# A graph layer with an adjacency product and two normalisations: the last group of 512 adjacency rows transposed by DMA instead of by TensorE

## The chip, the cores and the metric

The kernel runs on one core of a Trainium2 chip. The metric is the device time of one launch in microseconds (us), the median of three runs. TensorE does the matrix products, VectorE (DVE in the rows) and ScalarE (ACT) the elementwise work, GpSimd (POOL) small elementwise work and some DMA issues, SyncE (SP) issues most DMAs. Each engine runs its own instructions in order; between engines, and from DMAs, semaphores order the work.

## The reference, cut to what matters

```
w_norm = (weight - mean(weight)) / std(weight)
weight_q = quant(w_norm)                    # levels -7..7
xq = round(min(input / act_alpha, 1) * 15)
support = relu(xq @ weight_q * scales)
q = round(min(support / act_alpha2, 1) * 15)
x1 = layernorm(x + (adj @ q) * scales)

B = 0.5 * (adj + adj.T) + I                 # adjacency, made symmetric
dinv = rowsum(B) ** -0.5
y = adj @ (dinv * B * dinv) @ x1            # as called: Coefficient2 = A = adj
out = layernorm(x1 + y)
```

adj is 2048 x 2048 in float32, x is 2048 x 512. Every product with adj is done with adj split in two float16 parts, high and low, so that the sum has nearly float32 accuracy.

## The kernel before, in words

The product adj @ q contracts over the columns of adj, and TensorE wants the contracted index on the partitions. So the kernel keeps adj transposed in SBUF: `at_hi` and `at_lo`, each 16 blocks of 128 partitions by 2048, float16. They are made in four groups S = 0..3 of 512 rows (J = 4 row blocks of 128, NB = 16 column blocks k):

1. SyncE loads the group's rows as they lie into `nat`, eight loads of 512 KB (four row blocks j, two halves h; `load_nat`, L223). VectorE takes the largest magnitude of each half row (`row_max`, L674), `largest` and `scales` (L680, L687) make one power-of-two scale for the group; in between TensorE spreads the value over the partitions with a product with ones (`spread`, L946, L951).
2. TensorE transposes 128 x 128 squares into one PSUM bank for each k (`turn`, L981, four transposes at L994). ScalarE scales them into `at_hi` and sums each partition on the way (`at_high`, L455, L460: the column sums of adj), VectorE makes the rest, `at_lo` (`at_low`, L706, L709). The row sums of adj come from another pass of ScalarE over `nat` (`sum_rows`, L446, L452).
3. TensorE multiplies: `times_q(m, k)` (L1016) adds two products, high and low, to row block m. For group S = 1..3 the function `group` (L1050) walks m = 4S+j, j = 0..3, and k = 0..15, 64 steps in all, and puts the transposes of group S+1 between steps by a list of step numbers written by hand (L1068, L1069); the spread of the next group goes with its k = 2. In group 2 the spread of group 3 stands at step 17. Group 3 has no transposes between its steps.

As each row block m is done, VectorE adds x and takes the moments (`moments`, L713: L729, L732, L734), GpSimd forms the reciprocal deviation (`rstd`, L377), ScalarE writes the normalised block in float32 and as float16 `z` (`x1_out`, L475), GpSimd makes the low half (`z_low`) and stores both (`store`, L399). SyncE loads x for it (`load_x`), and loads `z` back later (`load_z`) into the space of `nat`.

The second part starts with `times_z(n)` (L1072, L1091), n = 0..31: a product with pairs of blocks of B. A pair is made by `load_pair` (SyncE), `add(n)` (VectorE, L741, L745: adj plus its transpose), `b_high(n)` (ScalarE, L486, L504) and `b_low(n)` (VectorE, L756, L761). B needs dinv, so the first pair waits for the whole degree: row sums (L867), column sums of four groups (`degree_term`, L772), L877, L878, a power on GpSimd (L410), L883 and L885. `b_high(0)` also waits until every stored `z` block of 0..11 has left the buffer `bb` that it shares with B. GpSimd does `rstd(11)` before the power (L406 to L412). Pair 2 of B waits on ScalarE behind x1_out(14), pair 3 behind x1_out(15) (L589 to L592). After `times_z` follows `times_u`, the product adj @ u (L1104, L1114), and the last normalisation.

At the start the weight is quantised and the input x is clipped and rounded (`clip_x`, `levels`) before TensorE transposes it (`turn_x`, L954) and multiplies with the weight (`times_w`, L964). GpSimd clips blocks 2, 3, 5, 7 and so on and the third weight block (L341, L362), VectorE clips the others (L622). `keep_warm(n)` (L930) gives TensorE n transposes of no use. The four scalar parameters are loaded by ScalarE behind two of the four weight loads (L513 to L517), and a product with ones spreads them (L939).

Of the kernel before, what the change touches and what calls it, by code (L numbers as in the profile page):

```python
# [7 lines left out]
F16 = mybir.dt.float16  # L8
U8 = mybir.dt.uint8
I32 = mybir.dt.int32  # L10
ALU = mybir.AluOpType
# [15 lines left out]
def build(nc, x, adj, sf, weight, wgt_alpha, act_alpha, act_alpha2, out):  # L27
# [21 lines left out]
    with ExitStack() as ctx:  # L49
# [55 lines left out]

        xr = at_hi[:, :, N // 2:N].bitcast(F32)
# [33 lines left out]
        w_level_pool = sem("w_level_pool")  # L140
        wi_done = sem("wi_done")
        x_clip = sem("x_clip")
        x_clip_pool = sem("x_clip_pool")
# [18 lines left out]
        rs_done = sem("rs_done")  # L162
        x2_ready = sem("x2_ready")
# [51 lines left out]
        def _(sp):  # L215
            for c in range(FC // 2):
                sp.dma_start(wr[:, c, :], w_v[:, c, :]).then_inc(ld_w[c], 16)
# [19 lines left out]
            def load_z(k):  # L237
                sp.wait_ge(tb_ready, NS * NB)
                sp.wait_ge(rs_done, NS * 2 * J)
                sp.wait_ge(st_z[k % 2], 16 * (k // 2) + 16)  # L240
                sp.dma_start(z[:, k, :, :], z_d[k]).then_inc(ld_z[k], 16)

            def load_pair(n):
# [3 lines left out]
                else:  # L247
                    sp.wait_ge(s1_ready, NB)
# [17 lines left out]

            load_half(1, 0)
# [8 lines left out]
            load_pair(0)  # L276
            load_pair(1)
# [6 lines left out]
            for m in range(9, NZD + 1):  # L284
                load_x(m)
# [35 lines left out]
        def _(pool):  # L321
# [15 lines left out]
            def clips(b):  # L337

                return b > 1 and (b == 2 or b % 2 == 1)

            def clip_x(b):  # L341

                for g, (first, n) in enumerate(LOADS):
                    if first <= b < first + n:
                        pool.wait_ge(ld_x[g], 16)
                pool.wait_ge(par_step, 2)
                nc.gpsimd.tensor_scalar(xr[:, b, :], xr[:, b, :], pinv[:, ALPHA_A:ALPHA_A + 1], 1.0, ALU.mult,  # L347
                                        ALU.min).then_inc(x_clip_pool, 1)

            def levels(b):  # L350

                if clips(b):
                    pool.wait_ge(x_clip_pool, sum(clips(i) for i in range(b + 1)))
                else:
                    pool.wait_ge(x_clip, sum(not clips(i) for i in range(b + 1)))
# [5 lines left out]
            pool.wait_ge(w_top, 3)  # L361
            nc.gpsimd.tensor_scalar(wr[:, 2, :], wr[:, 2, :], -BITS_W, MAGIC, ALU.max, ALU.add).then_inc(w_level_pool, 1)  # L362
            levels(2)
            clip_x(3)
            levels(3)
            clip_x(5)
            levels(4)
            levels(5)
# [52 lines left out]
        def _(act):  # L421
# [16 lines left out]
            def weight_int(c):  # L438

                if c == 2:  # L440
                    act.wait_ge(w_level_pool, 1)
                else:
                    act.wait_ge(w_level, min(c, 2) + 1)
# [18 lines left out]

            def normalise(m):
# [11 lines left out]
            def x1_out(m):  # L475
# [3 lines left out]
                if m >= NZD:  # L479
                    act.wait_ge(tb_ready, NS * NB)  # L480
# [32 lines left out]
            for c in range(FC // 2, FC):  # L513
                act.dma_start(wr[:, c, :], w_v[:, c, :]).then_inc(ld_w[c], 16)
# [33 lines left out]
            at_high(1, 0, 1, 2, 3, 4, 5, 6, 7)  # L548
            x1_out(0)
            at_high(1, 8, 9, 10, 11)  # L550
            x1_out(1)
            at_high(1, 12, 13, 14, 15)

            for j in range(J):
                sum_rows(2, j, 0)
            x1_out(2)
            for j in range(J):
                sum_rows(2, j, 1)
            at_high(2, 0, 1, 2, 3, 4, 5)
            x1_out(3)  # L560
            at_high(2, 6, 7, 8)
            x1_out(4)
            at_high(2, 9, 10, 11, 12)
            x1_out(5)
            at_high(2, 13, 14, 15)

# [591 lines left out]
```

## Time and profile before

| | us |
|---|---|
| median of 3 runs | 540.2 (539.57 to 540.57) |
| the profiled execution, its own time | 538.71 |
| its span, first to last instruction | 536.9 |
| TensorE busy | 520.3 (97%) |
| VectorE, ScalarE, GpSimd busy | 313.3, 195.6, 113.9 |
| mean granted clock of TensorE | 0.994 |

The profile is one execution, and its rows give starts in us from the first instruction. PE is TensorE's matmuls, PEld its weight loads, which overlap. A wait names the instruction that came last before the engine went on. Stages in the trace before: the first product from 16.1 to 59 us, group 0 from 59 to 98.6, group 1 to 134.9, group 2 to 172.75, group 3 to 200.34, `times_z` to 366.1, `times_u` to 532.0.

### The profile page before, as it was taken

How to read it: one execution, taken by the hardware profiler on the slowest of the kernel's cores; microseconds unless marked ns; L12 is line 12 of the kernel's file. 1: busy time of each engine (PE TensorE's matmuls, PEld its weight loads, DVE VectorE, ACT ScalarE, POOL GpSimd, SP SyncE). 2: the span in 40 equal slices, each digit the busy share in tenths (PEclk: the TensorE clock that was granted, in tenths of full speed). 3: DMA queues.
4: the chain of work that ended last, by engine and by line, in shares of the span. 5: the costliest groups of instructions: out<-in, count | busy, mean ns of one | idle time of the engine just before them, and what ended most of it. 6: DMA issues, size and time to landing. Idle time of an engine off the chain costs nothing.

```text
span 536.9 us, 6704 instructions
## 1 busy us (share of the span) xinstructions
PE 520.3 (97%) x2603; PEld 273.3 (51%) x2603; DVE 313.3 (58%) x466; ACT 195.6 (36%) x361; POOL 113.9 (21%) x194
## 2 busy tenths in 40 slices
PE   6899999999899999999999999999999999999996
PEld 6687756556465444444444444444444444444444
DVE  5698687786995684889888978852022211121122
ACT  3488786876875234224324223311011010001000
POOL 3997101425335745000000000000011010010001
PEclk8999999999999999999999999999999999999999
DMA  8900272948724652432332323203012112112111
GB/s 321 382 2 2 78 275 62 372 155 284 244 100 152 242 176 79 137 106 91 118 101 96 116 81 117 97 21 118 0 59 100 39 40 78 40 39 72 47 40 39
DMA packets 27239, 63.34 MB, mean 118 GB/s; under 512 B 2632, under 2 KB 2888, under 8 KB 27080
## 3 DMA queue, kind: packets, MB, share of 16 engines
q1 hardware_dynamic: 24528, 54.93, 29.9%
q0 software_dynamic: 2240, 7.34, 3.5%
q10 hardware_dynamic: 440, 0.66, 0.3%
q8 instruction: 20, 0.33, 0.2%
q14 instruction: 11, 0.09, 0.0%
HBM read 50.33 MB, written 11.53 MB: 115 GB/s over the span
## 4 chain that ended last, share of the span: by engine, by line
PE 87%; DVE 4%; POOL 3%; DMA 3%; issue 1%; ACT 1%; ACTq 0%; SPq 0%; POOLq 0%; DVEq 0%
PE ps L1114 31%; PE ps L1091 31%; PE ps L1021 16%; PE ps L977 5%; PE ps L994 4%; DMA nat<-in_adj_dram 2%; DVE rmax L677 2%; POOL at_hi L347 1%; PE ps L960 1%; DMA par<-in_L_gnn_act_alpha_dram 1%; POOL at_hi L356 1%; DVE at_lo L709 0%; POOL at_lo L362 0%; DVE lnb L729 0%; ACT bb L483 0%
## 5 line engine op out<-in xcount | busy, mean ns | idle before, releaser
L1091 PE MATMUL ps<-nat,bb 128*128 128x512 f16 x768 | 165.9, 379 | 0.0
L1091 PEld LDWEIGHTS ps<-nat,bb 128*128 128x128 f16 x768 | 75.1, 98 | 90.6
L729 DVE SCALAR_TENSOR_TENSOR lnb<-ps,c,lnb 128x512 f32<-128x512 f32 x31 | 23.1, 747 | 132.3 <-PE ps L1114 130.2
L1021 PE MATMUL ps<-q_u,at_hi 128*128 128x512 f16 x256 | 97.0, 379 | 0.0
L1021 PE MATMUL ps<-q_u,at_lo 128*128 128x512 f16 x256 | 97.0, 379 | 0.0
L472 ACT ACTIVATE x1t<-lnb,rv 128x512 f32<-128x512 f32 x31 | 25.2, 811 | 177.2 <-POOL rv L389 177.2
L504 ACT ACTIVATE bb<-sa,dk 128x512 f16<-128x512 f32 x64 | 44.2, 717 | 102.7 <-DVE sa L745 70.8
L1114 PE MATMUL ps<-q_u,at_hi 128*128 128x512 f16 (+2 forms) x272 | 76.7, 366 | 0.0
L1114 PE MATMUL ps<-nat,at_hi 128*128 128x512 f16 (+2 forms) x272 | 76.7, 366 | 0.0
L761 DVE SCALAR_TENSOR_TENSOR bb<-sa,dk,bb 128x512 f16<-128x512 f32 x64 | 47.3, 764 | 31.0 <-ACT bb L504 30.9
L382 POOL TENSOR_TENSOR rv<-mv,cst 128x1 f32<-128x1 f32 x15 | 2.8, 189 | 292.3 <-DVE mv L734 292.3
L709 DVE SCALAR_TENSOR_TENSOR at_lo<-ps,s_a,at_hi 128x512 f16<-128x512 f32 x64 | 44.9, 746 | 16.9 <-ACT at_hi L460 16.7
L460 ACT ACTIVATE at_hi<-ps,s_a 128x512 f16<-128x512 f32 x64 | 43.2, 681 | 17.6 <-PE ps L994 9.9
L1114 PE MATMUL ps<-q_u,at_lo 128*128 128x512 f16 (+2 forms) x136 | 49.5, 366 | 0.0
L1114 PE MATMUL ps<-nat,at_lo 128*128 128x512 f16 (+2 forms) x136 | 49.5, 366 | 0.0
L741 DVE SCALAR_TENSOR_TENSOR sa<-at_hi,inv_a,sa 128x1024 f32<-128x1024 f16 x32 | 41.2, 1289 | 2.2 <-DMA sa<-in_adj_dram 2.2
L745 DVE SCALAR_TENSOR_TENSOR sa<-at_lo,inv_a,sa 128x1024 f32<-128x1024 f16 x32 | 41.2, 1287 | 1.1
L1114 PEld LDWEIGHTS ps<-q_u,at_hi 128*128 128x128 f16 x272 | 26.3, 98 | 29.6
L1114 PEld LDWEIGHTS ps<-nat,at_hi 128*128 128x128 f16 x272 | 26.3, 98 | 29.3
L1021 PEld LDWEIGHTS ps<-q_u,at_lo 128*128 128x128 f16 x256 | 25.0, 98 | 25.5
L1021 PEld LDWEIGHTS ps<-q_u,at_hi 128*128 128x128 f16 x256 | 25.0, 98 | 25.0
L677 DVE TENSOR_REDUCE rmax<-nat 128x1 f32<-128x1024 f32 x32 | 37.2, 1207 | 0.2 <-DMA nat<-in_adj_dram 0.2
(107 smaller groups left out, 497.5 us busy)
## 6 DMA issues: line engine op xcount, KB each, us to landing
nat<-in_adj_dram SPq DMA_DIRECT2D x32, 512.0 KB, 8.9
sa<-in_adj_dram SPq DMA_DIRECT2D x32, 512.0 KB, 3.6
lnb<-in_x_dram SPq DMA_DIRECT2D x16, 256.0 KB, 3.6
x_scratch<-x1t POOLq DMA_DIRECT2D x16, 256.0 KB, 2.8
lnb<-x_scratch SPq DMA_DIRECT2D x16, 256.0 KB, 2.7
out_dram<-x1t SPq DMA_DIRECT2D x15, 256.0 KB, 2.1
at_hi<-in_x_dram SPq DMA_DIRECT2D x3, 1024.0 KB, 13.6
z_scratch<-bb POOLq DMA_DIRECT2D x12, 256.0 KB, 5.8
```

What stands on the lines that cost most here:

```text
L460: nc.scalar.activation(at_hi[:, k, S * F:(S + 1) * F], ps[:, TB + k % 4, :], ACT.Copy, scale=s_a[:, S:S + 1], accum_out=colsum[:, k, S:S + ...
L472: nc.scalar.activation(x1t[:, i, :], ts[:, i, :], ACT.Identity, scale=rv[:, i, 1:2], bias=rv[:, i, 2:3]).then_inc(ln_out, 1)
L504: nc.scalar.activation(bb[:, n % 2, 0, kk, :], sa[:, n % 2, kk, :], ACT.Copy, scale=dk[:, k:k + 1]).then_inc(bh_done, 1)
L677: nc.vector.tensor_reduce(rmax[:, h * J + j:h * J + j + 1], nat[:, j, h * (N // 2):(h + 1) * (N // 2)], AX.X, ALU.max, apply_absolute_valu ...
L709: nc.vector.scalar_tensor_tensor(out=at_lo[:, k, S * F:(S + 1) * F], in0=ps[:, TB + k % 4, :], scalar=s_a[:, S:S + 1], in1=at_hi[:, k, S * ...
L741: nc.vector.scalar_tensor_tensor(out=v, in0=at_hi[:, 2 * p:2 * p + 2, G * F:(G + 1) * F], scalar=inv_a[:, G:G + 1], in1=v, op0=ALU.mult, o ...
L745: nc.vector.scalar_tensor_tensor(out=v, in0=at_lo[:, 2 * p:2 * p + 2, G * F:(G + 1) * F], scalar=inv_a[:, G:G + 1], in1=v, op0=ALU.mult, o ...
L761: nc.vector.scalar_tensor_tensor(out=bb[:, n % 2, 1, kk, :], in0=sa[:, n % 2, kk, :], scalar=dk[:, k:k + 1], in1=bb[:, n % 2, 0, kk, :], o ...
L977: mm = nc.tensor.matmul(ps[:, b % 2, :], xit[:, b % 4, t, c * P:(c + 1) * P], wi[:, c, :], start=(c + t == 0), stop=(c == FC - 1 and t == 1))
L1021: mm = nc.tensor.matmul(ps[:, m % J, :], a[:, k, m * P:(m + 1) * P], q_sb[:, k, :], start=(k == 0 and a is at_hi), stop=(k == NB - 1 and a ...
L1091: mm = nc.tensor.matmul(ps[:, u_bank(i), :], bb[:, n % 2, a, kk, j * P:(j + 1) * P], z[:, k, t, :], start=(k == 0 and a + t == 0), stop=(k ...
L1114: mm = nc.tensor.matmul(out, a[:, k, b * P:(b + 1) * P], u[:, t, c], start=(k == order[0] and a is at_hi and t == 0), stop=(k == order[-1] ...
```

## The change

- Group 3 is no longer transposed by TensorE. ScalarE scales `nat` as it lies into a high part `sa_h` (four buffers in the space of `sa`) with the row sums on the way, eight instructions of 128 x 1024 (`last_high`); VectorE makes the low part in place in `nat` (`last_low`, eight); SyncE issues 16 transposing DMAs of 256 KB, from these into `at_hi` and `at_lo` (`transpose_last`). The column sums of group 3 then come from 16 instructions of VectorE over the finished blocks (`last_columns`).
- `times_q` of group 3 waits for the four transposes of its row block alone. The pair loads 0 and 1 move behind the transposes. The spread of group 3 goes from step 17 to step 28 of group 2, the transposes of group 2 go one or two steps later in group 1.
- VectorE does all clips, two blocks at a time from block 2, and the third weight block; the parameters are loaded first, ahead of the weight, whose four loads all go to SyncE; the counts of `keep_warm` change from 17 and 15 to 12, 17, 4 and 12.
- `x1_out` and `moments` of blocks 0 to 5 move behind the splits of their group, moments(10) moves ahead of the column sums; moments(11) stays behind L878.

```diff
@@ SyncE
-            for c in range(FC // 2):
+            for c in range(FC):
                 sp.dma_start(wr[:, c, :], w_v[:, c, :]).then_inc(ld_w[c], 16)
...
+            def transpose_last(n):
+
+                j, h = n // 2, n % 2
+                k, c = slice(h * H, (h + 1) * H), slice((NZD + j) * P, (NZD + j + 1) * P)
+                sp.wait_ge(nh_done, n + 1)
+                sp.dma_start_transpose(at_hi[:, k, c], sa_h[:, n % J, :]).then_inc(tr_hi[n], 16)
+                sp.wait_ge(nl_done, n + 1)
+                sp.dma_start_transpose(at_lo[:, k, c], nat_l[:, j, h, 0, :]).then_inc(tr_lo[n], 16)
...
-            load_pair(0)
-            load_pair(1)
...
-            for m in range(9, NZD + 1):
-                load_x(m)
+            for n in range(H):
+                transpose_last(n)
+                if n % 2 == 1:
+                    load_x(9 + n // 2)
+            load_pair(0)
+            load_pair(1)
@@ GpSimd
-            levels(0)
-            levels(1)
-            clip_x(2)
...
+            for b in range(6):
+                levels(b)
             for b in range(NB):
-                if b + 6 < NB and clips(b + 6):
-                    clip_x(b + 6)
@@ ScalarE
+            def last_high(*ns):
+
+                for n in ns:
+                    j, h = n // 2, n % 2
+                    act.wait_ge(sc_done, NS)
+                    act.wait_ge(ld_nat[j][h], 16 * NS)
+                    if n >= J:
+                        act.wait_ge(tr_hi[n - J], 16)
+                        act.wait_ge(nl_done, n - J + 1)
+                    nc.scalar.activation(sa_h[:, n % J, :], nat[:, j, h * (N // 2):(h + 1) * (N // 2)], ACT.Copy,
+                                         scale=s_a[:, NS - 1:NS], accum_out=rowsum[:, NZD + j, h:h + 1]).then_inc(nh_done, 1)
...
-            for c in range(FC // 2, FC):
-                act.dma_start(wr[:, c, :], w_v[:, c, :]).then_inc(ld_w[c], 16)
...
-            for j in range(J):
-                sum_rows(3, j, 0)
-            sum_rows(3, 0, 1)
-            sum_rows(3, 1, 1)
+
             x1_out(6)
-            sum_rows(3, 2, 1)
-            sum_rows(3, 3, 1)
-            at_high(3, 0, 1, 2, 3, 4, 5, 6)
+            last_high(0, 1, 2, 3, 4, 5)
             x1_out(7)
-            at_high(3, 7, 8, 9, 10)
+            last_high(6, 7)
             x1_out(8)
-            at_high(3, 11, 12, 13, 14)
             x1_out(9)
-            at_high(3, 15)
             x1_out(10)
@@ VectorE
+                if c == FC // 2:
+                    dve.wait_ge(par_all, 1)
...
+                v = xr[:, b:b + blocks, :]
+                nc.vector.tensor_scalar(v, v, pinv[:, ALPHA_A:ALPHA_A + 1], 1.0, ALU.mult,
+                                        ALU.min).then_inc(x_clip, blocks)
...
+            def last_low(*ns):
+
+                for n in ns:
+                    j, h = n // 2, n % 2
+                    dve.wait_ge(nh_done, n + 1)
+                    nc.vector.scalar_tensor_tensor(out=nat_l[:, j, h, 0, :], in0=nat[:, j, h * (N // 2):(h + 1) * (N // 2)],
+                                                   scalar=s_a[:, NS - 1:NS], in1=sa_h[:, n % J, :], op0=ALU.mult,
+                                                   op1=ALU.subtract).then_inc(nl_done, 1)
+
+            def last_columns(*ks):
+
+                for k in ks:
+                    if k == 0:
+                        for s in range(2 * J):
+                            dve.wait_ge(tr_hi[s], 16)
+                            dve.wait_ge(tr_lo[s], 16)
+                    else:
+                        dve.wait_ge(cs_done, k)
+                    nc.vector.tensor_tensor_reduce(bb[:, 1, 0, 0, :], at_hi[:, k, (NS - 1) * F:], at_lo[:, k, (NS - 1) * F:],
+                                                   1.0, 0.0, ALU.add, ALU.add, colsum[:, k, NS - 1:NS]).then_inc(cs_done, 1)
...
-            at_low(3, 0, 1)
+            last_low(0, 1)
             moments(7)
-            at_low(3, 2)
+            last_low(2, 3)
+            moments(8)
...
+            last_low(7)
...
+            moments(10)
...
             for S in range(NS - 1):
-                at_low(3, 12 + S)
+                last_columns(S)
                 degree_term(S)
-            at_low(3, 15)
+            last_columns(*range(NS - 1, NB))
+            dve.wait_ge(cs_done, NB)
             degree_term(NS - 1)
-            moments(10)
@@ TensorE
-            keep_warm(17)
+            keep_warm(12)
...
+            keep_warm(17)
             pe.wait_ge(w_mom, 1)
...
+                        if S == NS - 1 and k == 0:
+                            for n in range(2 * j, 2 * j + 2):
+                                pe.wait_ge(tr_hi[n], 16)
+                                pe.wait_ge(tr_lo[n], 16)
+                        elif S < NS - 1 and j == 0:
                             pe.wait_ge(at_done, S * NB + k + 1)
                         times_q(S * J + j, k)
...
-            group(1, places([20, 23, 27, 30, 33, 35, 38, 40, 42, 45, 47, 49, 51, 53, 55, 57]))
-            group(2, places([9, 12, 17, 20, 23, 26, 28, 31, 33, 36, 38, 41, 43, 46, 48, 51]))
+            group(1, places([20, 24, 29, 32, 35, 37, 40, 42, 44, 46, 48, 50, 52, 54, 56, 58]))
+            group(2, {(1, 12): 0})
```

## Rows read from the trace of the kernel before

**Rows 1.** The page: busy time of the engines, and the chain by engine.
```profile
PE 520.3 (97%) x2603; PEld 273.3 (51%) x2603; DVE 313.3 (58%) x466; ACT 195.6 (36%) x361; POOL 113.9 (21%) x194
...
PE 87%; DVE 4%; POOL 3%; DMA 3%; issue 1%; ACT 1%; ACTq 0%; SPq 0%; POOLq 0%; DVEq 0%
```

**Rows 2.** Windows, busy us: groups 2, 3, first B blocks; PE, PEld, DVE, ACT, POOL.
```profile
134.93:172.75 37.82, 35.31 (x196) 20.37 (x195) 30.32 (x60) 27.04 (x59) 14.71 (x29) 1.00 0.44 155
172.75:200.34 27.59, 27.59 (x129) 12.51 (x128) 20.14 (x28) 7.30 (x12) 15.82 (x18) 1.00 0.66 226
200.34:215.90 15.56, 15.56 (x73) 7.06 (x72) 7.83 (x12) 6.23 (x10) 7.19 (x12) 1.00 0.25 85
```

**Rows 3.** Waits: engine, line, waited for, us in total, times, longest.
```profile
PE ps L951 <- DVE at_lo L685: 3.7, 2, 2.5
...
PE ps L960 <- POOL at_hi L356: 2.4, 2, 1.3
```

**Rows 4.** Groups of instructions by form: busy us, mean ns, idle before.
```profile
L761 DVE SCALAR_TENSOR_TENSOR bb<-sa,dk,bb 128x512 f16<-128x512 f32 x64 | 47.3, 764 | 31.0 <-ACT bb L504 30.9
...
L709 DVE SCALAR_TENSOR_TENSOR at_lo<-ps,s_a,at_hi 128x512 f16<-128x512 f32 x64 | 44.9, 746 | 16.9 <-ACT at_hi L460 16.7
...
L741 DVE SCALAR_TENSOR_TENSOR sa<-at_hi,inv_a,sa 128x1024 f32<-128x1024 f16 x32 | 41.2, 1289 | 2.2 <-DMA sa<-in_adj_dram 2.2
...
L452 ACT ACTIVATE dump<-nat 128x1024 uint8<-128x1024 f32 x32 | 33.7, 1054 | 1.7
...
L347 POOL TENSOR_SCALAR at_hi<-at_hi,pinv 128x512 f32<-128x512 f32 x8 | 16.3, 2038 | 0.8
...
L627 DVE TENSOR_SCALAR at_hi<-at_hi,pinv 128x512 f32<-128x512 f32 x8 | 5.7, 711 | 0.0
```

**Rows 5.** The chain of waits in order of time: start us, us, what.
```profile
145.80 0.41 DVE at_lo L685
...
146.26 0.49 PE ps L951 x2
...
148.04 0.44 PE ps L994 x4
```

**Rows 6.** Timeline, VectorE, GpSimd and ScalarE, up to the fourth pair of B blocks.
```profile
147.49 0.16 DVE L698 RECIPROCAL s_a<-inv_a 128x1 f32<-128x1 f32 x1
...
169.10 0.74 DVE L729 SCALAR_TENSOR_TENSOR lnb<-ps,c,lnb 128x512 f32<-128x512 f32 x1
...
170.71 0.14 DVE L877 TENSOR_SCALAR deg<-deg 128x16 f32<-128x16 f32 x1
...
172.84 0.75 DVE L729 SCALAR_TENSOR_TENSOR lnb<-ps,c,lnb 128x512 f32<-128x512 f32 x1 [1.79 <-PE ps L1021]
...
176.16 1.26 POOL L384 TENSOR_SCALAR rv<-mv 128x1 f32<-128x1 f32 x1
...
186.63 2.56 ACT L504 ACTIVATE bb<-sa,dk 128x512 f16<-128x512 f32 x4 [5.85 <-DMA z_scratch<-bb]
...
187.38 2.74 DVE L761 SCALAR_TENSOR_TENSOR bb<-sa,dk,bb 128x512 f16<-128x512 f32 x4 [3.60 <-ACT bb L504]
...
213.39 1.86 DVE L761 SCALAR_TENSOR_TENSOR bb<-sa,dk,bb 128x512 f16<-128x512 f32 x2 [3.49 <-ACT bb L504]
```

**Rows 7.** The page: DMA issues, KB each, median us to landing.
```profile
nat<-in_adj_dram SPq DMA_DIRECT2D x32, 512.0 KB, 8.9
...
lnb<-in_x_dram SPq DMA_DIRECT2D x16, 256.0 KB, 3.6
...
out_dram<-x1t SPq DMA_DIRECT2D x15, 256.0 KB, 2.1
```

**Rows 8.** Timeline of the first 23 us.
```profile
7.55 0.36 PE L939 MATMUL ps<-par,at_lo 128*128 128x4 f32 x2 [2.25 <-DMA par<-in_L_gnn_act_alpha_dram]
...
10.65 0.21 DVE L662 TENSOR_SCALAR wst<-wst,pinv 128x1 f32<-128x1 f32 x1 [0.45 <-POOL wst L335]
...
22.94 0.66 PE L960 MATMUL ps<-ident,at_hi 128*128 128x128 f32 x4 [1.30 <-POOL at_hi L356]
```

More of the change, by code:

```diff
@@ L162, in build @@
         rs_done = sem("rs_done")
+        nh_done = sem("nh_done")
+        nl_done = sem("nl_done")
+        tr_hi = [sem(f"tr_hi{s}") for s in range(2 * J)]
+        tr_lo = [sem(f"tr_lo{s}") for s in range(2 * J)]
+        rs_scaled = sem("rs_scaled")
+        cs_done = sem("cs_done")
         x2_ready = sem("x2_ready")
@@ L247, in load_pair @@
                 else:
-                    sp.wait_ge(s1_ready, NB)
+                    for s in range(2 * J):
+                        if s % J // 2 == n:
+                            sp.wait_ge(tr_hi[s], 16)
+                    sp.wait_ge(nl_done, 2 * J)
                 G, p = n // H, n % H
@@ L335, in _ @@
             nc.gpsimd.tensor_tensor(wst[:, 6:7], wst[:, 5:6], nhalf[:, 0:1], ALU.pow).then_inc(w_tot, 1)
[L337 to L348, printed above, removed]
             def levels(b):
[L352 to L355, printed above, removed]
+                pool.wait_ge(x_clip, b + 1)
                 nc.gpsimd.tensor_scalar(xr[:, b, :], xr[:, b, :], BITS_A, MAGIC, ALU.mult, ALU.add).then_inc(x_int, 1)
-            levels(0)
-            levels(1)
-            clip_x(2)
[L361 to L368, printed above, removed]
+            for b in range(6):
+                levels(b)
             for b in range(NB):
-                if b + 6 < NB and clips(b + 6):
-                    clip_x(b + 6)
                 pool.wait_ge(clip_done, b + 1)
@@ L438, in weight_int @@
             def weight_int(c):
[L440 to L443, printed above, removed]
+                act.wait_ge(w_level, c + 1)
                 nc.scalar.activation(wi[:, c, :], wr[:, c, :], ACT.Copy, bias=-MAGIC).then_inc(wi_done, 1)
@@ L479, in x1_out @@
                 if m >= NZD:
-                    act.wait_ge(tb_ready, NS * NB)
+                    for s in range(2 * J):
+                        act.wait_ge(tr_lo[s], 16)
                 elif m >= 2:
@@ L711, in at_low @@
                                                    op0=ALU.mult, op1=ALU.subtract).then_inc(at_done, 1)
+            def last_low(*ns):
[8 more added lines that the diff above has]
+                    if k == 0:
+                        for s in range(2 * J):
+                            dve.wait_ge(tr_hi[s], 16)
[4 more added lines that the diff above has]
+                                                   1.0, 0.0, ALU.add, ALU.add, colsum[:, k, NS - 1:NS]).then_inc(cs_done, 1)
             def moments(m):
@@ L816, in _ @@
             moments(0)
-            at_low(1, 5, 6, 7)
+            at_low(1, 5, 6, 7, 8, 9, 10, 11)
             moments(1)
-            at_low(1, 8, 9, 10, 11, 12, 13, 14, 15)
+            at_low(1, 12, 13, 14, 15)
+            for j in range(J):
+                row_max(2, j, 0)
             moments(2)
-            for h in range(2):
-                for j in range(J):
-                    row_max(2, j, h)
+            for j in range(J):
+                row_max(2, j, 1)
             largest(2)
@@ L832, in _ @@
             moments(5)
-            at_low(2, 9, 10, 11)
-            row_max(3, 0, 0)
-            at_low(2, 12, 13)
-            row_max(3, 1, 0)
-            at_low(2, 14, 15)
-            row_max(3, 2, 0)
-            row_max(3, 3, 0)
+            at_low(2, 9, 10, 11, 12, 13, 14, 15)
+            for j in range(J):
+                row_max(3, j, 0)
             moments(6)
@@ L1055, in group @@
                         if at is not None:
-                            if at == 2:
+                            if S == NS - 2:
+                                spread(S + 1)
+                            elif at == 2:
                                 turn(S + 1, 2)
```

77 lines of the change are left out of this document (38 added, 39 removed).

## The prediction

> **What bounds the kernel now.** I read the page first: TensorE is busy 97% of the span and carries 87% of the chain [rows 1]. So time leaves this kernel only where TensorE gets less work or waits less. The windows then show where something can be gained. Group 3 of the first product, which has no transposes among its steps, takes 27.59 us for 64 steps, 0.431 us a step; group 2 takes 37.82 us for the same 64 steps with the transposes of group 3 among them [rows 2]. The 10.2 us between them are a wait of 2.5 us for the row maxima [rows 3], 16 sets of four transposes at 0.44 us (7.0 us), and the spread [rows 5]. Of TensorE's other waits the list shows 1.2 us more at a spread (group 1) and 2.4 us for GpSimd at the start [rows 3]. The last view is the timeline around the first blocks of B, because the new work goes there: it tells how much slack the other engines have behind TensorE.
>
> **What leaves TensorE.** 64 transposes, 7.0 us. The spread of group 3 moves from step 17 to step 28. Group 2 begins at 134.93 [rows 2], so it is asked for at 134.93 + 28 x 0.431 = 147.0, and its operand was ready at 145.80 + 0.41 = 146.2 [rows 5]: the 2.5 us go. In group 1 the spread moves two steps later (0.9 us), and VectorE no longer sits behind normalised blocks of ScalarE there: I drop the 1.2 us, between 0 and 1.2. If nothing else were late, group 3 would end at 134.93 + 0.2 + 128 x 0.431 = 190.3 on the scale of the trace before, in place of 200.34.
>
> **The start.** GpSimd's clips of 2.04 us each leave it, VectorE's take 0.71 [rows 4]. I count from the last scalar of the weight, 10.65 + 0.21 [rows 8]: five weight instructions of at most 0.7, a low part of 0.7, three more weight instructions, a low part, a double clip of 1.0 to 1.4, the factors, a low part, the second double clip and one rounding on GpSimd come to 21 to 21.8, where block 4 was turned at 22.94 after a wait of 1.30 [rows 8]. That is 1.1 to 1.9 earlier; I take 1.5. Parameters first: their product ran at 7.55 after a wait of 2.25 [rows 8] and would come earlier, but 17 more idle transposes now stand between it and the product of the weight's mean. That can give back up to 1.5 us, so the start is worth 0 to 2.5. The additional half clip per block on VectorE in the first product stays beside TensorE's 2.3 us a block as long as VectorE keeps its lead; I cost it at nothing, and 0.5 us if the lead is used up.
>
> **What the other engines now do for group 3.** All on the scale of before, group 2 beginning at 134.93. The scale is ready 147.49 + 0.16 - 146.26 = 1.4 us after the spread starts [rows 5, 6], so at 148.4. ScalarE's first high part, a copy of 128x1024 as L452 (1.05 us [rows 4], about 0.2 for the accumulator), ends at 149.7. Then VectorE is the pace: eight low parts. They have L741's shape, 1.29 [rows 4], 1.25 apart: 10.0 us. Four moments (7 to 10) at 170.71 - 169.10 = 1.6 us [rows 6]: 6.4. Small ones 0.5. The last low part ends near 165.0, moments(10) at 166.6. ScalarE's eight high parts (10 us) replace eight row-sum passes and 16 high parts and are hidden under VectorE.
>
> **The transposing DMAs** have no row. Sixteen of 256 KB go out as VectorE delivers, one per 1.0 us on average. Near rows: 256 KB land in 2.1 us as a store and 3.6 us as a load [rows 7]; four loads of 512 KB on one queue overlap and land in 8.9, so 256 KB take about 1 us of the queue. I take 1 us each and 2.5 us to the last landing: 167.5. Bounds: from 0.65 us each (hidden, last landing 167) to one landing before the next starts, 2.1 us x 16 = 34 us from 149.7, so 183 to 185, 17 us later. The cover of the fast case is VectorE's 16 us; without it TensorE waits as well as VectorE, and ScalarE's fifth high part waits for the first transpose.
>
> **The column sums.** Sixteen instructions of 128x512, each waiting for the one before. Nearest: L761, two operands from SBUF, 0.76, and L709, 0.75; a one-operand clip of the same width takes 0.71 on average [rows 4]. I take 0.76: 12.2 us, bounds 0.45 to 0.85. With three degree terms between, the last one, L877 and L878 (1.1 us): 167.5 + 13.3 = 180.8. In the trace before this point was at 170.9 [rows 6]. **This is the step on which the forecast hangs**: TensorE is now 10 us early, while the degree, on which the first block of B waits, is 10 us late.
>
> **What is queued behind it.** moments(11) stays behind L878: 182.4. From there the chain of before repeats: GpSimd's rstd(11) from 176.16, the power, the z store, b_high(0) at 186.63 once the store has left `bb`, b_low(0) at 187.38 and 0.75 for one block, 188.1 [rows 6]. That is 12.0 us, so the first block of B is ready at 194.5, against TensorE free at 190.3: a wait of 4.2 us where there were 12 us of slack. The next link is worse. Pairs 0 and 1 give TensorE 10.4 us, but pair 3 is finished only after four more moments, two pair loads (the second queued behind two z loads on SyncE), two additions and the normalised blocks that stand before it on ScalarE: before, its first block was ready at 213.39 + 0.75 = 214.1, 26.0 us after the first block of pair 0 [rows 6]. TensorE asked for it at 215.9 [rows 2], 1.8 us later. With 194.5 it comes at 220.5, and TensorE runs from there at its own rate.
>
> **Sum.** Pair 3 at 220.5 in place of 215.9: +4.6. The shifts ahead of group 2 move everything together: -1.2 (group 1), -1.5 (start). +1.9 us on the profiled execution's 538.7: 540.6. The median of the runs is 1.5 above that execution, so 542.1.
>
> The clock: rows 2 show the full clock, 2.4 GHz, in all three stretches; waits of 4 to 8 us between pairs may drop it to 1.2, but pairs 0 to 2 have that much room before pair 3, so I add nothing, at most 2 us.
>
> **Rivals.**
> (1) *TensorE sets the pace after all.* The column sums take half of what I assume (0.45 us: -5.0), or the chain to B is shorter by as much. For: they are float16 on both sides, and the single clips are short. Against: L741 and L761 read float16 and are not short [rows 4]. Time 540.2 + 1.9 - 5.0 = 537. If the chain never binds, the whole of 7.0 + 2.5 + 1.2 + 1.5 is left: 528. The Trainium skill, VectorE: DVE Perf Modes, The perf-mode tier table, gives tensor_tensor on 16-bit operands twice the rate, an estimated 0.42 us for 512 elements, and the sum would be 537. No row here has two 16-bit inputs.
> (2) *The DMAs set the pace.* At 1.5 us each the last lands at 149.7 + 24 + 1.5 = 175.2, 7.7 later: 550; at 2.1, with 17 later: 559. Below 1.1 us each they are hidden. For: nothing in the trace transposes in flight, SyncE issues them in order, and x loads stand between. Against: the store rows. The Trainium skill, Advanced Engine Details and Errata, DMA Advanced Topics, has a rule against this change: its table calls transposes worse where hardware makes the descriptors, as for SyncE. The Trainium skill, DMA: Bandwidth & Descriptors, Latency and other measured facts, has a transpose at 261 GB/s in one kernel, by which 256 KB would take an estimated 1.0 us and the sum would stand. No row tells them apart.
> (3) *It evens out.* Shorter column sums or an earlier last landing take back 2 us: within 0.2%.
>
> **How the numbers follow.** A measurement of this kernel can tell about 0.2%, 1.1 us, from no change. Forecast (VectorE's chain, +1 to +5): 0.35. Rival 2: 0.20. Rival 1: 0.30. Rival 3: 0.15. So faster 0.30, same 0.15, slower 0.55. The likeliest case alone spans 541 to 546. The range takes in the start (0 to 2.5), the column sums and rival 2 up to 1.8 us each: 532 to 554.
>
> **What would show it.** In the profile after: group 2 of about 28 us with no transposes and no wait at its spread; the waits list of TensorE headed by L1091 waiting for the low part of B, 4 us before pair 0 and up to 8 before pair 2; L878 near 178 (180.8 less the shifts); 16 column sums at 0.76; transposing DMAs whose landing follows their issue by 2 to 3 us and whose issues follow VectorE. Rival 2 would show TensorE waiting inside group 3 and SyncE issuing late; rival 1 no wait of L1091 worth naming. The prediction is wrong if pair 3 does not wait, or if the last transpose lands more than 4 us after its low part is ready.

## The result, and the profile after

The changed kernel takes 558.12 us (median of 4 runs, 556.42 to 560.26) against 539.88 us (538.74 to 540.57) for the kernel before on the same chip: a ratio of 1.034, 95% interval 1.030 to 1.039. It is 18 us slower. The forecast was 542.1 us with a range up to 554; rival 2, the DMAs set the pace, had 550 at 1.5 us each and 559 at 2.1 us. The profiled execution took 560.26 us, with a span of 558.4; before, 538.7 and 536.9.

The page of the changed kernel: busy time by engine, the DMA packets, and the chain by engine.

```profile
PE 521.5 (93%) x2552; PEld 268.6 (48%) x2552; DVE 322.7 (58%) x493; ACT 184.6 (33%) x329; POOL 102.5 (18%) x185
...
DMA packets 44136, 67.55 MB, mean 121 GB/s; under 512 B 19528, under 2 KB 19784, under 8 KB 43976
...
PE 81%; DVE 7%; SPq 3%; POOL 3%; DMA 2%; issue 2%; ACT 1%; ACTq 0%; POOLq 0%; DVEq 0%
```

Against [rows 1] TensorE has fewer instructions and still a span 21.5 us longer: it waits. SPq, SyncE's queue, which had 0% of the chain, has 3%. The waits of TensorE say where (engine and line, what was waited for, us in total, times, longest):

```profile
PE ps L1043 <- DVE lnb L746: 13.9, 1, 13.9
PE ps L1119 <- DVE bb L778: 12.2, 2, 7.6
PE ps L982 <- POOL at_hi L361: 2.4, 2, 2.0
```

The 3.7 us at the spreads [rows 3] are gone, as forecast. In their place stand 13.9 us inside group 3, which only rival 2 had, and 12.2 us for the low part of B. SyncE's timeline shows the start of it all (start us, length of the issue, what):

```profile
147.35 1.34 SPq L282 DMA_TRANSPOSE at_hi<-sa  x1
148.74 1.33 SPq L284 DMA_TRANSPOSE at_lo<-nat  x1
150.51 1.23 SPq L282 DMA_TRANSPOSE at_hi<-sa  x1
...
155.06 2.90 SPq L284 DMA_TRANSPOSE at_lo<-nat  x1
...
167.13 3.05 SPq L284 DMA_TRANSPOSE at_lo<-nat  x1
170.23 0.58 SPq L242 DMA_DIRECT2D lnb<-in_x_dram  x1
...
176.41 1.34 SPq L284 DMA_TRANSPOSE at_lo<-nat  x1
```

No transposing DMA occupies SyncE for less than 1.23 us, and some take 3. From 150.5 to 177.8 the queue has practically no gap: the issues no longer follow VectorE, whose last low part was ready at 163.9 (the forecast's 165.0, less the 2.7 us that it gave to group 1 and the start, was 162.3). The queue even holds up the engines that feed it: ScalarE waits 2.8 and 0.7 us for transposes to land before its last two high parts, and VectorE 1.6 us for an x load that stands between them. The timeline of VectorE, TensorE and ScalarE then shows what that delays (in brackets: idle before, and its releaser):

```profile
182.03 0.69 DVE L727 CUSTOM_DVE_ANT_0 bb<-at_hi,at_lo 128x512 f16<-128x512 f16 x1 [14.58 <-DMA at_lo<-nat]
...
194.33 0.17 DVE L898 TENSOR_SCALAR degm<-deg 128x16 f32<-128x16 f32 x1
194.44 0.75 DVE L746 SCALAR_TENSOR_TENSOR lnb<-ps,c,lnb 128x512 f32<-128x512 f32 x1
...
195.34 0.59 PE L1043 MATMUL ps<-q_u,at_hi 128*128 128x512 f16 x1 [13.94 <-DVE lnb L746]
...
207.85 2.56 ACT L508 ACTIVATE bb<-sa,dk 128x512 f16<-128x512 f32 x4 [5.81 <-DMA z_scratch<-bb]
...
208.60 2.74 DVE L778 SCALAR_TENSOR_TENSOR bb<-sa,dk,bb 128x512 f16<-128x512 f32 x4 [3.57 <-ACT bb L508]
...
235.47 1.21 DVE L778 SCALAR_TENSOR_TENSOR bb<-sa,dk,bb 128x512 f16<-128x512 f32 x1 [3.50 <-ACT bb L508]
```

VectorE stands idle for 14.6 us until the last transpose has landed, then does the sixteen column sums, the degree (to L898), and only then moments(11) at 194.44. That instruction frees the bank which the last quarter of group 3 writes: hence TensorE's 13.9 us. The first low part of B starts at 208.60 and pair 3's at 235.47, where before it was 187.38 and 213.39 [rows 6]. Windows over the same stretch give TensorE's side of it (busy us of PE, PEld, DVE, ACT, POOL; granted clock; DMA share; GB/s). They run over group 2 with the first three row blocks of group 3 (two rows), the wait inside group 3 (two rows), pairs 0 and 1, the first 4.2 us of pair 2, and the 2.2 us after them:

```profile
132.60:161.00 28.40, 28.40 (x135) 13.09 (x133) 23.73 (x39) 11.29 (x18) 12.45 (x17) 1.00 0.80 191
161.00:181.40 20.40, 20.40 (x95) 9.03 (x93) 4.16 (x8) 5.69 (x8) 9.87 (x16) 1.00 1.13 245
181.40:187.00 5.60, 0.00 (x1) 0.00 (x0) 4.86 (x16) 0.00 (x0) 0.00 (x0) 0.97 0.97 342
187.00:195.30 8.30, 0.00 (x0) 0.00 (x0) 7.85 (x25) 0.00 (x0) 0.00 (x0) 0.50 0.27 101
...
209.40:222.20 12.80, 12.75 (x48) 5.15 (x48) 10.84 (x15) 3.08 (x5) 6.42 (x8) 0.82 0.56 186
...
229.76:234.00 4.24, 4.24 (x10) 1.49 (x11) 2.15 (x4) 0.69 (x1) 1.01 (x3) 0.50 0.55 186
234.00:236.20 2.20, 2.20 (x11) 0.98 (x10) 0.73 (x1) 2.05 (x4) 1.23 (x2) 0.91 0.00 0
```

Group 2 began 2.3 us earlier than in [rows 2], and TensorE has no idle time up to 181.4. What the change was to give on TensorE, it gave: without the wait group 3 would have ended at 181.4 + 16 x 0.431 = 188.3, and the forecast's 190.3 less 2.7 was 187.6. Then the engine stands, and in its wait the clock falls from 2.4 to 1.2 GHz (granted 0.97 in the first 5.6 us, 0.50 in the 8.3 us after); pairs 0 and 1 take 12.75 us, at a mean granted clock of 0.82, in place of 10.4, and after 7.6 us more of waiting pair 2 begins at 1.2 GHz again.

### The profile page after: what moved, and what is told of

The parts are those of the page before. It is cut to its first block, busy times and chain, and to the rows that moved or that the text cites. A ratio compares the mean times of both kernels' runs of the same rounds, so it can differ in the third digit from the quotient of the medians.

```text
span 558.4 us, 6673 instructions
## 1 busy us (share of the span) xinstructions
PE 521.5 (93%) x2552; PEld 268.6 (48%) x2552; DVE 322.7 (58%) x493; ACT 184.6 (33%) x329; POOL 102.5 (18%) x185
## 4 chain that ended last, share of the span: by engine, by line
PE 81%; DVE 7%; SPq 3%; POOL 3%; DMA 2%; issue 2%; ACT 1%; ACTq 0%; POOLq 0%; DVEq 0%
PE ps L1141 30%; PE ps L1119 28%; PE ps L1043 12%; PE ps L999 5%; PE ps L1016 4%; DVE bb L727 2%; SPq L284 1%; SPq L282 1%; DVE nat L714 1%; PE ps L982 1%; DMA at_lo<-nat 1%; DVE bb L778 1%; POOL rv L381 1%; PE ps L953 1%; POOL rv L383 1%
## 5 line engine op out<-in xcount | busy, mean ns | idle before, releaser
L1119 PE MATMUL ps<-nat,bb 128*128 128x512 f16 x768 | 170.6, 386 | 12.2 <-DVE bb L778 12.2
L1043 PE MATMUL ps<-q_u,at_hi 128*128 128x512 f16 x256 | 98.5, 385 | 13.9 <-DVE lnb L746 13.9
L1043 PE MATMUL ps<-q_u,at_lo 128*128 128x512 f16 x256 | 98.4, 385 | 0.0
L705 DVE SCALAR_TENSOR_TENSOR at_lo<-ps,s_a,at_hi 128x512 f16<-128x512 f32 x48 | 33.5, 745 | 8.5 <-ACT at_hi L451 8.5
L451 ACT ACTIVATE at_hi<-ps,s_a 128x512 f16<-128x512 f32 x48 | 32.5, 685 | 12.5 <-PE ps L1016 9.9
```

Of the source, the lines that this page charges most:

```text
L451: nc.scalar.activation(at_hi[:, k, S * F:(S + 1) * F], ps[:, TB + k % 4, :], ACT.Copy, scale=s_a[:, S:S + 1], accum_out=colsum[:, k, S:S + ...
L705: nc.vector.scalar_tensor_tensor(out=at_lo[:, k, S * F:(S + 1) * F], in0=ps[:, TB + k % 4, :], scalar=s_a[:, S:S + 1], in1=at_hi[:, k, S * ...
L1043: mm = nc.tensor.matmul(ps[:, m % J, :], a[:, k, m * P:(m + 1) * P], q_sb[:, k, :], start=(k == 0 and a is at_hi), stop=(k == NB - 1 and a ...
L1119: mm = nc.tensor.matmul(ps[:, u_bank(i), :], bb[:, n % 2, a, kk, j * P:(j + 1) * P], z[:, k, t, :], start=(k == 0 and a + t == 0), stop=(k ...
```

## The experiments

Two theories to begin with. **A**, the chain: late landings, the column sums on VectorE, moments(11), GpSimd and the z store, pair 0, pair 3, as the forecast had it, with a bigger DMA term. **B**: the 13.9 us bank wait is itself the loss. The numbers of an experiment are its median and its ratio to the kernel before on the same chip, with a 95% interval. The medians of the kernel before were 539.88 us for the changed kernel; 538.64 for moments(11) early, no column sums and the two kinds of copies; 538.58 for the high halves alone, both cures without the column sums, and the late spread alone; 539.0 for the others. Gains in us are differences of ratios times 539.

**moments(11) early.**
```diff
+            moments(11)
             for S in range(NS - 1):
                 last_columns(S)
...
-            moments(11)
```


> The changed kernel with one edit: moments(11) stands ahead of the column sums of group 3 instead of behind L898. Theory A (the transposing DMAs set the pace and everything behind them is one chain): the last transpose still lands near 182, TensorE's wait of 13.9 us for a bank in group 3 goes, but the first block of B comes only earlier by what leaves the chain behind the column sums, one moments and GpSimd's work on block 11, 5 to 6 us: about 552 us. Theory B (the wait for the bank is itself the loss): its 13.9 us go, about 544 us.

Measured: 552.8 us, ratio 1.025 (1.021 to 1.029). The wait inside group 3 is gone and TensorE simply waits longer for B (engine, line, waited for, total, times, longest):

```profile
PE ps L1119 <- DVE bb L778: 22.3, 2, 15.5
```

This bears out A: the bank wait lay inside the wait for B, and only about 5 us came back (3.3 us either way by the intervals). By B 14 us would have. The two traces give the chain's share: from the first column sum to the first low part of B it is 26.6 us in the changed kernel (182.03 to 208.60) and 21.8 here (179.19 to 201.02), so moments(11) and GpSimd's work on it were worth 4.7 us there. The last landing came 2.8 us earlier in this profiled execution because its whole timeline does: the first transposing DMA goes out at 144.88 in place of 147.35, and from there to the first column sum it is 34.3 us against 34.7.

**No column sums of group 3.**
```diff
             for S in range(NS - 1):
-                last_columns(S)
                 degree_term(S)
-            last_columns(*range(NS - 1, NB))
-            dve.wait_ge(cs_done, NB)
+            for t in range(2 * J):
+                dve.wait_ge(tr_hi[t], 16)
+                dve.wait_ge(tr_lo[t], 16)
```


> The changed kernel without the sixteen column sums of group 3 (this part of the degree is left out); the degree still waits for all transposes. Theory A (late landing, then a chain of VectorE): 12 us less, 546 us, last landing still near 182. Theory C (my prediction: the column sums are the decisive step): below the kernel before, 538 us or less.

Measured: 546.5 us, 1.013 (1.010 to 1.016). 1.034 less 1.013 is 11.4 us (3 us either way by the intervals), against the 11.8 us that the column sums take (182.03 to 193.80). Theory C, 538 us or less, is out. The column sums lie on the path with about their full price.

**Plain copies in place of the transposing DMAs**, in runs of 256 bytes and of 1 KB. (P is 128 elements of 2 bytes, F is 512.)
```diff
-                sp.dma_start_transpose(at_hi[:, k, c], sa_h[:, n % J, :])
+  256 B:        sp.dma_start(at_hi[:, k, c], sa_h[:, n % J, :].rearrange("p (a b) -> p a b", b=P))
+  1 KB:         sp.dma_start(at_hi[:, 2 * n:2 * n + 2, 3 * F:], sa_h[:, n % J, :].rearrange("p (a b) -> p a b", b=F))
```
(the low half likewise; for 1 KB, TensorE waits for all sixteen ahead of group 3).

> The changed kernel with each of the sixteen transposing DMAs replaced by a plain copy of the same 256 KB into the same blocks, in runs of 256 bytes, so that group 3 is multiplied untransposed. Theory A1 (transposing is slow because of its short runs in the DMA engines): issue to landing stays at 4 to 5 us and the last lands after 178, within 3 us of the changed kernel's 558. Theory A2 (it is the transposing instruction itself, its issue or its path): each is issued in 0.4 us, the last lands near 167, and the time is 542 to 545 us, my forecast's case.

> As the copies of 256-byte runs, with runs of 1 KB, and group 3 waits for all sixteen. Both A1 and A2: the last lands near 167 and the time is 542 to 546 us. If this one is slow as well, it is neither the run length nor the transposing but the 4 MB that pass.

Measured: 552.2 us, 1.024 (1.019 to 1.028), and 546.1 us, 1.012 (1.008 to 1.016). What the same 4.2 MB do to the DMA engines between 147 and 182 us is in the view of the DMAs: the packets, then the groups of issues with the median us to landing. The changed kernel, transposing:

```profile
DMA packets 18136, 7.41 MB, mean 212 GB/s; under 512 B 17088, under 2 KB 17088, under 8 KB 18134
...
at_hi<-sa SPq DMA_TRANSPOSE x8, 4.1
at_lo<-nat SPq DMA_TRANSPOSE x8, 5.1
```

Plain copies in 256-byte runs:

```profile
DMA packets 18449, 8.47 MB, mean 242 GB/s; under 512 B 16855, under 2 KB 16855, under 8 KB 18447
...
at_hi<-sa SPq DMA_DIRECT2D x8, 256.0 KB, 5.5
at_lo<-nat SPq DMA_DIRECT2D x8, 256.0 KB, 5.5
```

Plain copies in 1 KB runs:

```profile
DMA packets 6978, 9.99 MB, mean 285 GB/s; under 512 B 576, under 2 KB 4672, under 8 KB 6976
...
at_hi<-sa SPq DMA_DIRECT2D x8, 256.0 KB, 3.8
at_lo<-nat SPq DMA_DIRECT2D x8, 256.0 KB, 4.0
```

A transposing DMA goes out as packets under 512 bytes, and so do the copies in 256-byte runs. The first column sum in VectorE's timeline, with 256-byte runs:

```profile
175.79 0.69 DVE L727 CUSTOM_DVE_ANT_0 bb<-at_hi,at_lo 128x512 f16<-128x512 f16 x1 [10.72 <-DMA at_lo<-nat]
```

and with 1 KB runs:

```profile
167.17 0.69 DVE L727 CUSTOM_DVE_ANT_0 bb<-at_hi,at_lo 128x512 f16<-128x512 f16 x1 [1.75 <-DMA at_lo<-nat]
```

So 182.0 transposing, 175.8 in small pieces, 167.2 in large ones. Of 14.9 us, 8.6 go with the size of the pieces and 6.2 with the transposing itself (8.1 and 6.6 when each is counted from its own first issue, at 147.35, 147.71 and 147.15). The 6.2 us are all there when the last issue begins: 176.41 transposing, 170.20 with 256-byte runs, and 5.5 us from there to the landing in both. The experiment with 256-byte runs fell between its two expectations: neither account of the DMAs is the whole. The one with 1 KB runs, at the upper end of its 542 to 546, is the telling one for the design: with the last landing 2.3 us after the forecast's 164.8, the kernel is still 1.2% slower than before.

**Only the high halves transposed.**
```diff
-                sp.dma_start_transpose(at_lo[:, k, c], nat_l[:, j, h, 0, :]).then_inc(tr_lo[n], 16)
...
+            for n in range(2 * J - 1):
+                nc.gpsimd.memset(at_lo[:, 2 * n:2 * n + 2, 3 * F:], 0.0).then_inc(tr_lo[n], 16)
```
(the last two blocks' tails on VectorE, since other data lie there until then).

> The changed kernel with the eight transposing DMAs of the low halves left out (group 3's low operand is set to zero by GpSimd in group 1 instead, so the low half of group 3 is missing from the product and the column sums). Eight transposing DMAs of 256 KB and three x loads remain on SyncE. Theory R (each transposing DMA takes a share of the queue's time, 1.9 us where sixteen went out): eight need 15 us, the last lands at 164 to 168, the column sums start when VectorE has its own work done, and the time is that of the fast plain copies or a little less: 543 to 547. Rival F (a transposing DMA has a pace of its own, 3 us or more from one to the next, whatever else stands in the queue): the last lands at 172 or later and the time is 549 to 553.

Measured: 544.8 us, 1.011 (1.008 to 1.013): theory R. Its column sums and degree:

```profile
164.58 0.69 DVE L731 CUSTOM_DVE_ANT_0 bb<-at_hi,at_lo 128x512 f16<-128x512 f16 x1 [0.66 <-issue]
...
178.61 0.17 DVE L903 TENSOR_SCALAR degm<-deg 128x16 f32<-128x16 f32 x1
```

VectorE waits for no DMA any more. Its issues on SyncE and their landings (min, median, max us) are short too:

```profile
L282 SPq DMA_TRANSPOSE at_hi<-sa x8: 1231/1262/1940, 145.6 to 160.0; - x8
...
DMA to landing us min/median/max: 3.0/3.5/4.2
```

This is the case that my forecast assumed, with transposes hidden under VectorE, and it lands at 544.8 where I forecast 542.1. Theory F, a pace of 3 us or more for each transposing DMA, is out.

**Both cures: 1 KB copies and moments(11) early**, and then **without the column sums as well**. Their edits are the ones above, together.

> The changed kernel with both cures: plain copies in 1 KB runs in place of the transposing DMAs (so group 3's operands are left untransposed, and group 3 waits for all sixteen) and moments(11) ahead of the column sums. If late landings and the late moments(11) are separate terms of one chain, they add: 546.1 - 5.5 = 540.6 (539.5 to 542), still no faster than the kernel before, because sixteen column sums on VectorE and the chain behind them remain. Rival: TensorE's own wait of 6.8 us for the sixteen copies at the head of group 3 binds once the chain is shorter: 543 to 546. If it falls under 537.5, the column sums are not what keeps the design from paying.

> The changed kernel with all three suspects out: plain copies in 1 KB runs in place of the transposing DMAs (group 3's operands are left untransposed, and group 3 waits for all sixteen), moments(11) early, and the sixteen column sums of group 3 left out (the degree lacks group 3's part). The kernel before the change takes 539. VectorE is without a gap from the low parts to the degree in the kernel with the copies and moments(11) early, so I expect the column sums' 12.3 us to come off the chain before pair 3 now, until TensorE itself binds: pair 3 then waits for nothing (6.8 us less) and the time is 545.4 - 6.8 = 538.6 with TensorE's artificial wait of 7 us at the head of group 3 still in it, range 536 to 540; without that wait it would be 531.5. Rival: the chain from pair 0 to pair 3 is fixed by something else (SyncE, GpSimd), and the time stays at 542 or more.

Measured: 545.4 us, 1.012 (1.009 to 1.014), for the first: my sum was wrong. With the transposing DMAs, moments(11) went into VectorE's idle wait for free. Here that wait is short and no longer holds it: moments(11) itself begins only at 167.07, when the copies had landed too (the last at 166.9) and the column sums could have begun, and it pushes them back from 167.17 to 169.50:

```profile
167.07 0.75 DVE L746 SCALAR_TENSOR_TENSOR lnb<-ps,c,lnb 128x512 f32<-128x512 f32 x1 [2.41 <-ACT bb L487]
...
169.50 0.69 DVE L727 CUSTOM_DVE_ANT_0 bb<-at_hi,at_lo 128x512 f16<-128x512 f16 x1 [0.66 <-issue]
...
193.76 2.74 DVE L778 SCALAR_TENSOR_TENSOR bb<-sa,dk,bb 128x512 f16<-128x512 f32 x4 [3.60 <-ACT bb L508]
```

Pair 0 is 1.9 us earlier than with the copies alone (195.66), pair 3 1.6 us, and within their intervals the two kernels take the same time. That is less than a third of the 5.5 us expected. The time lies in the range of the rival that I gave, TensorE's wait for the copies, but the rival does not explain it: afterwards TensorE still waits 6.8 us for B (before pair 2, not pair 3 as I wrote). Without column sums: 534.9 us, 0.992 (0.989 to 0.994). That is 10.7 us less than with them and about 4 us faster than the kernel before; TensorE no longer waits for B at all. It is also below the range that I gave, 536 to 540. I had counted the wait of 6.8 us and not what follows it: in the kernel with both cures the granted clock is 0.50 in the first 4.3 us of pair 2 (214.08 to 218.40), where half of the time, 2.2 us, is lost, and here it is 1.00 throughout. The two profiled executions differ by 9.3 us, and these two terms make 9.0 of it.

**The parts that have nothing to do with group 3's new way.** Start alone; start with the new orders of groups 1 and 2; both with a later spread of group 3; and the later spread alone. In all of them TensorE still turns group 3. The edit of the last two (the first two are the parts of the diff so named):
```diff
-            group(2, places([9, 12, 17, 20, 23, 26, 28, 31, 33, 36, 38, 41, 43, 46, 48, 51]))
+            group(2, places([14, 18, 24, 27, 30, 32, 35, 37, 39, 42, 44, 46, 48, 51, 53, 55]))
```


> The kernel before with the change's start alone (four weight loads on one queue, parameters first, all clips on VectorE in pairs, third weight block on VectorE, the new counts of idle transposes); everything after the first product's start as it was. My forecast put the start at -1.5 us (0 to -2.5), so 537.1 against 538.6. The trace of the changed kernel speaks for a rival: there the mean of the weight's product came later (9.04 in place of 7.89 us) and block 4 was turned at 22.75 against 22.94, so the start is worth 0.2 us and the time is 538.4 (within 0.2% of before).

> The start as in b_start, and the change's new order of groups 1 and 2 on ScalarE and VectorE with the new places of group 1's transposes; group 3 is turned by TensorE as before. In the changed kernel group 2 began 2.3 us earlier than before, so if nothing is given back later this is 538.6 - 2.3 = 536.3 (range 535.5 to 537.2), the two spread waits on TensorE shrink from 3.7 to about 2.5 us. Rival: what comes earlier in group 2 is given back at the spread of group 3 (its wait for the row maxima grows), and the time is 537.5 to 538.6.

> b_order with the steps of group 2 at which TensorE turns group 3 moved later (the spread at step 24 in place of 17, so 3 us later, the last at 55 in place of 51). If TensorE is what sets the pace, the 2.5 us that it waits at this spread go: 2 to 2.5 us less than b_order, 534 to 535, 0.8% below the kernel before. Rival: the degree comes 2 us later with the last block turned, the slack of 12 us before B takes it, and nothing changes against b_order but the wait; or the scale becomes late for block 3's place and a wait of 1 to 2 us comes up at the next transposes: then 536 to 537.

> The kernel before with nothing changed but the steps at which group 2 turns group 3's blocks (the spread at step 24 in place of 17). Its own wait of 2.5 us at this spread goes: 539 - 2.5 = 536.5 (535.5 to 537.5). Rival: the gain of the version with the start and the orders as well (5 us against before) comes from the late spread only together with those orders, and here the time is 538 to 539.

| kernel | median, us | ratio to before (95%) |
|---|---|---|
| start | 538.1 | 0.998 (0.996 to 1.000) |
| start and orders | 537.5 | 0.996 (0.995 to 0.998) |
| late spread alone | 537.1 | 0.996 (0.994 to 0.998) |
| start, orders and late spread | 534.0 | 0.990 (0.987 to 0.992) |

The start is worth 1.2 us (0.2 to 2.3), which doesn't decide between my 1.5 and the 0.2 of the trace. The orders add 0.7, an amount that the intervals don't separate from nothing, though TensorE's waits at the spreads shrink as expected, from 3.7 to 2.6 us. The late spread alone gives 2.1 us, near its own wait of 2.5. The three parts add up to 4.0 us and all together give 5.5, a difference that the intervals don't separate from nothing either. This is **the version that beats both kernels**, 1.0% below the one before and 4.3% below the changed one. Its waits of TensorE, the first three:

```profile
PE ps L933 <- POOL at_hi L338: 2.4, 2, 2.0
PE ps L904 <- POOL ident L328: 1.7, 1, 1.7
PE ps L1064 <- DVE bb L729: 1.6, 1, 1.6
```

Neither spread is in the list now. The last of the three isn't in the list of the kernel before: TensorE now waits 1.6 us for the low part of B ahead of pair 3 (1.2 with the start alone, 1.0 with the late spread alone), so a still later spread should buy little, which wasn't tried.

## Why the prediction was wrong

The direction was right and so was the path. The size was not, and nearly all of it comes from one step: **"The transposing DMAs": "I take 1 us each and 2.5 us to the last landing: 167.5."** On the scale of the profiled execution after, each link against the forecast (whose times are moved by the 2.7 us that it gave to group 1 and the start):

| link | forecast, us | measured, us | difference |
|---|---|---|---|
| last landing | 164.8 | 181.9 | +17.1 |
| column sums and degree, to the end of L898 | 13.3 | 12.6 | -0.7 |
| from there to pair 0's first block (208.60 + 0.75) | 13.7 | 14.85 | +1.1 |
| from there to pair 3's first block (235.47 + 1.21) | 26.0 | 27.3 | +1.3 |
| from pair 3's first block to the end of the span | 321.0 | 321.7 | +0.7 |

Together +19.6 on the 540.6 that I gave for the profiled execution, which took 560.3. That execution was the slowest of the four; the medians, 558.1 and 542.1, lie 16.0 apart. The difference lies ahead of group 3 and not in the DMA term: in the two experiments that keep all sixteen transposing DMAs everything came earlier (the last landing at about 179.1 and 181.2), but from the first of them to VectorE's first work on the result it took 34.3 and 35.2 us, here 34.7.

- **The DMA term.** The sixteen took SyncE from 147.35 to 177.75, 30.4 us with three x loads of 3.0 us among them, so 1.7 us each. The last went out at 176.4 where I had 162.3, 14.1 us later, and landed 5.5 us after that, not 2.5. Even at the shortest issues seen, 1.23 us for each transposing DMA and 0.56 for each x load, SyncE would have needed 21.4 us from 147.35, to 168.7. My bounds held this: the last landing of the slow one (183 to 185, less the shift of 2.7) was the true one, though partly by luck, since it put one landing before the next start, 2.1 us each, and the DMAs overlapped at 1.7. The error was to choose the fast end. I priced a transposing DMA by the bytes of ordinary loads and stores [rows 7], while the count of pieces is a good part of what it pays with: 17,088 packets under 512 bytes in these 35 us, where in the kernel before 300 went out in the whole of group 2 (134.93 to 172.75). So the store rows were no evidence. The Trainium skill, DMA: Bandwidth & Descriptors, Specifications, gives 512 bytes as the least transfer for full line rate; the trace agrees as far as it goes, 8.6 us between runs of 256 bytes and of 1 KB, but no run tests 512 itself.
- **Rival 2** described this with both of its signs: SyncE issuing late, and TensorE waiting inside group 3, though that wait came by way of moments(11) and a bank, not by way of an operand (0.3 us, once moments(11) is early). Its 559, at 2.1 us each, is close to the measured 558.1 in part by luck: the pace was 1.7, with 3 us more to the landing. I gave it 0.20, and a range that stops at 1.8 us each. The range should have reached to the bound that the text itself worked out. The Trainium skill, Advanced Engine Details and Errata, DMA Advanced Topics, calls transposes worse from hardware-made descriptors, and I weighed that against 261 GB/s from the other page. The trace gives 4.2 MB in 34.6 us (147.35 to about 181.9), 121 GB/s beside 3.2 MB of other traffic. The section X-Bar Transpose (TRN2) of the same page calls transposing DMAs of this chip as fast as regular ones: against copies in equal pieces they land 6.2 us later here.
- **The column sums** were right: 0.73 us apart (0.69 and an accumulator read of 0.08, partly overlapped) where I took 0.76. Rival 1, with 0.45, is refuted. The Trainium skill, VectorE: DVE Perf Modes, The perf-mode tier table, has twice the rate for tensor_tensor on 16-bit operands, from which I had estimated 0.42 us; this instruction, which also sums along the row, took 0.69, so it doesn't run at that rate.
- **moments(11).** I saw it queued behind L878 and priced it on the chain, but not the second one who waits for it, TensorE in group 3. That wait cost nothing of its own: TensorE, though at a granted clock of 0.50 for 5.0 us after it, still finished group 3 early enough to wait 4.6 us for pair 0.
- **The chain from the degree to pair 3** was longer by 1.1 and 1.3 us. The first is GpSimd's: its three instructions of rstd(11) took 4.2 us (196.23 to 200.44), before 3.0 (176.16 to 179.19). Of the second, 0.45 us is a misreading: I gave 0.75 us to the first block of pair 3, and that instruction took 1.20 in the trace before (from 213.39) and 1.21 in the one after. So the slack before pair 3 was 1.3 us and not 1.8.
- **The clock**, at which I added nothing (at most 2 us). My reason was that pairs 0 to 2 have room before pair 3. But pair 2 came late enough to be waited for, 7.6 us, and runs at 1.2 GHz for its first 4.2 us. Half of this, 2.1 us, is lost: pair 2 ends near 229.76 + 5.2 + 2.1 = 237.1, an estimate from half of the 10.4 us of two pairs, and pair 3, ready at 236.7, isn't waited for at all. So pair 3 was no longer the last link, which was one of my own signs of being wrong (the other, a last landing more than 4 us after its low part, came with 18.0), and 0.4 of the 0.7 us in the last line of the table is this.
- **The decision that the design doesn't pay** stands without the DMA term: at 544.8 us, with eight of the sixteen transposing DMAs left and those hidden, it is slower than before, as forecast at 542.1. Sixteen column sums, 11.8 us of VectorE behind the last landing, cost more than the 7.0 us of transposes that leave TensorE. Without them, and with 1 KB copies and moments(11) early, the kernel takes 534.9.

What stays open: how much of the 6.2 us of transposing is SyncE's own issue (at least 1.23 us each, against 0.59 for a copy) and how much is SyncE held up while earlier transfers are in flight. Column sums taken by TensorE from the blocks as they lie, ahead of the DMAs, were not tried. That the start's gain in the runs (1.2 us) doesn't show in the profiled execution need not mean much: in the eight profiled executions with this start (the changed kernel and the seven made from it), TensorE's wait of 2.0 us for GpSimd ends anywhere from 16.85 to 18.81, and in this one at 18.43.

## What to carry to other kernels

Price a DMA by its pieces as well as by its bytes, and where the trace has no row of that kind, let the range reach the slow bound. Before work is moved off the busiest engine, add up what the receiving engine must do *after the last piece has arrived*: nothing hides that tail but the slack in front of whoever waits for it (12 us here, all used up), however idle the engine is on average. And take a change apart before judging it: here a few lines that put a spread later were worth 1.0% together with the new start and orders, and were bundled with a part that cost over 4%.

## What the runs showed of the hardware that I had not expected

- A transposing DMA of 128x1024 16-bit elements occupies SyncE for 1.23 us at the least, where a plain copy of the same bytes in 256-byte or 1 KB runs takes 0.6 us when the queue is free. Under load single ones took up to 3.05 us.
- Eight of them landed in 3.5 us (median) and stayed hidden; sixteen, with twice the small packets, in 4.1 and 5.1, and the last of them 15 us later than copies in 1 KB runs. That looks like a loss that sets in where the queue and its engines are full and not one per instruction, but no run measured where.
- A wait of TensorE can cost more than its length: the granted clock was 0.97 in the first 5.6 us of the 13.9 and 0.50 in the 8.3 us after, and work that began after a wait of 7.6 us ran at 0.50 for 4.2 us before it had 2.4 GHz again. In the changed kernel later waits swallow most of this; with both cures, the wait of 6.8 us and the 2.2 us of half clock behind it go together once the column sums are gone.
